# Cross-attention and low-rank FFN on one core: the batch loops of all five engines written out

**Profiler page.** The page is one execution under the profiler, slowest core; times in us unless marked ns, Lnnn a source line. Parts: engine busy times, 40 slices in busy tenths (PEclk is TensorE's granted clock), DMA queues, the critical chain, the costliest instruction groups (busy, mean ns, idle before and its releaser), DMA issues. The chain is left out here.

```text
span 1084.7 us, 23225 instructions
## 1 busy us (share of the span) xinstructions
PE 1019.2 (94%) x7952; PEld 770.6 (71%) x7952; DVE 643.0 (59%) x1720; ACT 681.2 (63%) x1353; POOL 531.2 (49%) x435
## 2 busy tenths in 40 slices
PE   5899999999998999999899999999677999999998
PEld 4677777777776777777677777776455777777776
DVE  4445556556654655665465566546574777777775
ACT  3457666666765666676566667665544667766665
POOL 1154665576565557656555765666731212222220
PEclk9899999999999999999999999999888999999999
DMA  6300110201111020111102012002402111222211
GB/s 238 111 2 1 40 40 31 89 2 53 66 40 43 31 89 2 50 69 40 43 31 89 2 50 69 2 1 96 120 15 63 59 40 57 77 77 77 77 39 39
DMA packets 33713, 58.58 MB, mean 54 GB/s; under 512 B 5699, under 2 KB 6211, under 8 KB 33477
## 3 DMA queue, kind: packets, MB, share of 16 engines
q1 hardware_dynamic: 33604, 57.17, 15.8%
HBM read 40.39 MB, written 16.78 MB: 53 GB/s over the span
## 5 line engine op out<-in xcount | busy, mean ns | idle before, releaser
L694 DVE CUSTOM_DVE_ANT_0 score_ps<-score_ps,causal_add 128x128 f32<-128x128 f32 (+3 forms) x512 | 234.5, 527 | 103.2 <-PE score_ps L916 102.8
L556 ACT ACTIVATE turned<-ring 128x512 f32<-128x512 f32 (+1 forms) x256 | 135.5, 568 | 221.4 <-PE ring L923 221.2
L471 POOL TENSOR_TENSOR fold<-probs 128x1024 f32<-128x1024 f32 (+1 forms) x126 | 178.7, 1428 | 165.4 <-ACT probs L566 165.1
L566 ACT ACTIVATE probs<-score_ps,shift 128x128 f32<-128x128 f32 (+3 forms) x512 | 234.4, 552 | 4.2 <-DVE shift L694 4.2
L923 PE MATMUL ring<-ident,probs 128*128 128x128 f32 x1280 | 180.8, 278 | 6.9 <-DVE xnT L679 3.9
L923 PEld LDWEIGHTS ring<-ident,probs 128*128 128x128 f32 x1280 | 141.7, 140 | 43.4 <-issue 19.7
L471 POOL TENSOR_TENSOR fold<-fold 128x512 f32<-128x512 f32 (+1 forms) x94 | 137.4, 1462 | 5.4
L685 DVE COPY turned<-ring 128x512 f32<-128x512 f32 (+1 forms) x96 | 62.1, 646 | 119.7 <-PE ring L923 117.9
L1181 DVE TENSOR_TENSOR hT<-gelu,hT 128x512 fp32r<-128x512 f32 x128 | 103.6, 829 | 35.0 <-ACT hT L1165 34.3
L1158 ACT ACTIVATE gelu<-psf,b1c 128x512 f32<-128x512 f32 x128 | 88.3, 690 | 45.0 <-PE psf L1253 42.9
L1289 PE MATMUL psf<-hT,wkT 128*128 128x512 f32 x384 | 110.9, 404 | 4.1 <-DVE hT L1181 3.9
(11 more groups left out here) (125 smaller groups left out, 1372.7 us busy)
## 6 DMA issues: line engine op xcount, KB each, us to landing
vc<-in_ctx_dram SPq DMA_DIRECT2D x8, 1024.0 KB, 5.3
xbuf<-in_x_dram SPq DMA_DIRECT2D x8, 1024.0 KB, 5.4
xres<-in_x_dram SPq DMA_DIRECT2D x8, 1024.0 KB, 5.4
x_scratch<-xres SPq DMA_DIRECT2D x32, 256.0 KB, 2.0
vc<-x_scratch SPq DMA_DIRECT2D x32, 256.0 KB, 2.7
out_dram<-result SPq DMA_DIRECT2D x32, 256.0 KB, 2.2
probs<-in_L_xattn_Wk_dram SPq DMA_DIRECT2D x1, 1024.0 KB, 7.7
probs<-in_L_xattn_Wq_dram SPq DMA_DIRECT2D x1, 1024.0 KB, 7.9
```

Of the source, the lines that this page charges most:

```text
L471: pool.tensor_tensor(out, in0, in1, ALU.add).then_inc(done, 1)
L556: nc.scalar.activation(turned[:, (slot - 1) % 2, j, 0:width], bank(kind, ("t", slot, j))[:, 0:width], ACT.Copy).then_inc(leaves(kind, ("t" ...
L566: done = nc.scalar.activation(probs[:, par, h, c0:c1], score_ps[:, h, c0:c1], ACT.Exp, scale=-1.0, bias=shift[:, par, h, i:i + 1])
L694: done = nc.vector.tensor_tensor_reduce(out=score_ps[:, h, c0:c1], in0=score_ps[:, h, c0:c1], in1=causal_add[:, S - (c1 - c0):S], scale=1. ...
```

**Timings so far.**

- Median of three runs: 1087.53 us
- Profiled execution: own time, span: 1086.51 us, 1084.7 us
- TensorE matmul busy: 1019.2 us (94%)
- ScalarE busy: 681.2 us (63%)
- VectorE busy: 643.0 us (59%)
- GpSimd busy: 531.2 us (49%)
- Granted TensorE clock, mean: 0.984 of full speed

**Computes.**

```python
# x, ctx: (8, 512, 512) float32; 16 heads of 32; causal
def xattn(q, k, v):
    qh, kh, vh = heads(q @ Wq.T + bq), heads(k @ Wk.T + bk), heads(v @ Wv.T + bv)
    scores = einsum('bhqd,bhkd->bhqk', qh, kh) / sqrt(32)
    attn = softmax(where(tril, scores, -inf))
    return merge(einsum('bhqk,bhkd->bhqd', attn, vh)) @ Wo.T + bo

def ffn(x):                       # U1 512x128, V1 128x2048, U2 2048x128, V2 128x512
    return gelu((x @ U1) @ V1 + b1) @ U2 @ V2 + b2

x = x + xattn(layernorm(x), ctx, ctx)
x = x + ffn(layernorm(x))
```

**Change tried.** Every loop over batches becomes a loop of the program that writes the kernel: each engine gets a straight list of instructions, with constants as semaphore counts and addresses. Work, order and buffers are those of before.

```diff
-        def steps(eng, step):
-
+        def unrolled(step):
             step(0, "first")
-            with eng.Fori(0, (B - 2) // 2) as pair:
-                step(pair * 2 + 1, "mid", 1)
-                step(pair * 2 + 2, "mid", 0)
+            for b in range(1, B - 1):
+                step(b, "mid", b % 2)
             step(B - 1, "last")
...
-            steps(sp, step)
+            unrolled(step)
...
-            steps(pool, step)
+            unrolled(step)
...
-            steps(act, step)
+            unrolled(step)
...
-            steps(dve, step)
+            unrolled(step)
...
-            steps(pe, step)
+            unrolled(step)
...
-            with sp.Fori(0, B - 1) as j:
+            for j in range(0, B - 1):
                 step(j, False)
             step(B - 1, True)
...
-            with pool.Fori(1, B - 1) as j:
+            for j in range(1, B - 1):
...
-            with act.Fori(1, B - 1) as j:
+            for j in range(1, B - 1):
...
-            with dve.Fori(1, B - 1) as j:
+            for j in range(1, B - 1):
...
-            with pe.Fori(1, B - 1) as j:
+            for j in range(1, B - 1):
                 step(j, False)
             step(B - 1, True)
```

**After the run.** Run time stayed within half a per cent, down by 0.35%.

The kernel after takes 1083.39 us (median of eleven runs, 1080.95 to 1085.28) against 1086.93 us before, a ratio of 0.9965 with a 95% interval of 0.9955 to 0.9975: 3.5 us less. The profiled execution took 1082.57 us, with a span of 1080.6 us against 1084.7. Matmul busy time is as before (1018.4 us against 1019.2), and so are the other engines' busy times.

The account below looks back on a forecast made before the run. TensorE was taken to bound attention, and TensorE with the elementwise engines feeding it the FFN phase. 1087.5 us less 7.1 us for two jumps gave 1080.4 us; predicted 1080.5 us, range 1077 to 1084.

Parts of the forecast that it names:

- TensorE's two backward jumps in the attention phase: Pair loop of the attention phase: 7.1 us hang on them, from six batches' 566.74 us against 559.68 jump-free.
- the FFN loop's turns cost nothing: FFN loop: a step's first matmuls follow the previous output products without idle time, so six turns give about nothing.
- TensorE still has work queued: FFN loop: reason given for turns giving about nothing; work remains when the jump is made, later stalls being VectorE's.
- the register arithmetic and the other engines' jumps don't show: Other engines: register arithmetic comes off beside a busy TensorE and should not show; no size given.
- the sum: Whole kernel: 1087.5 us less 7.1 us for the two attention jumps gives 1080.4 us.
- The way to the other side: Six middle batches: TensorE out of instructions once each, about 3.5 us apiece, 21 us, giving 1101 us; slower had chance 0.04.

**Why the prediction held in its mechanism and was too high in its gain.**

**What made the kernel faster: TensorE's two backward jumps in the attention phase.** The prediction read their price off the trace, 7.1 us, as the time by which six middle batches exceeded six without a jump. That is what went: the middle batches took 566.74 us before and 559.97 us after. With TensorE's attention program alone written out, everything else looped, they took 559.20 us and the kernel 1081.09 us against 1087.57 us; with everything written out but that one program it took 1088.14 us, and both stalls were there again. The other programs brought no gain that the runs show.

The Trainium skill ("Runtime: NRT & Kernel Launch", section "Instruction fetch mechanics") says that fetching ahead is sequential, and that a taken branch whose target is not in the engine's window has to wait until that is fetched. The trace agrees: around the first turn the instruction queue q8 moved two blocks of 16 KB in 8 us and TensorE stood still for 2.21 us and then for another 1.00 us, both times with no event of another engine to explain it; with the program written out it had no such stall between 142.83 and 702.80 us. That q8 is TensorE's is read from the runs: at that place only q8 moved where TensorE alone was looped, and it did not move where TensorE alone was straight.

**That the FFN loop's turns cost nothing was right.** With the FFN phase alone written out the ratio was 1.0011 (0.9997 to 1.0025). The reason given, that TensorE still has work queued, was not tested. The traces offer another: from 950 to 1050 us, about three steps, the looped FFN phase fetched no instruction at all, where the straight one fetched three blocks for TensorE and three for the other engines. So the body of this loop was run again without a fetch, which fits a turn without a stall; which of the two reasons holds is not shown.

**That the register arithmetic and the other engines' jumps don't show was right.** With only TensorE's attention program straight, the other four still jumped and fetched at the turns, and the middle batches were not longer than after the whole change. TensorE's own register arithmetic is not part of the gain either: a middle batch without a jump took 93.28 us looped (141.96 to 235.24) and 93.27 us straight (142.83 to 236.10).

**The step that failed is the sum: 1087.5 less 7.1, with nothing put back.** The whole change was timed twice, and the gain was 3.5 us (1086.93 to 1083.39) and 4.8 us (1087.57 to 1082.81), about half to two thirds of the forecast. The 1083.39 us lies inside the range of 1077 to 1084 us, but only 0.6 us below its upper end: the width of the range held it, not the sum. The prediction took the longer program to be free everywhere outside of the jumps.
- One term that it left out is shown. At the end of the kernel, from the last output products on, 6.25 us became 7.32 us, and 7.18 us in a second trace of the same kernel, with a block of instructions fetched in the last 2 us. With VectorE's FFN loop put back the fetch was gone and the end took 6.28 us; with SyncE's put back it stayed at 7.17 us. This is 0.9 to 1.1 us. Neither TensorE, VectorE nor SyncE was later there. The last store was: it landed 3.0 to 3.1 us after its issue in the four traces with the fetch, and 2.0 to 2.1 us after it in the four without. In the four with the fetch, the store's last two or three packets moved behind the block of instructions. That the block held them up fits this and is not shown.
- A smaller one is possible: the FFN phase took 247.73 and 248.01 us in the two traces where all engines loop it, and 248.02 to 248.69 us in the four where all five have it straight. The two groups all but touch, and no run shows a cause.
- The rest is not settled by the runs. With the end's 1.0 us taken off, the sum would give 6.1 us, and the 1.3 to 2.6 us between that and the measured gains stay open. The times point to the end once more: with TensorE's attention straight, the two kernels without the late fetch gained 6.5 us (that program alone straight) and 6.0 us (all straight but VectorE's FFN loop), and those with it 3.5 and 4.8 us (the whole change) and 3.8 us (all straight but SyncE's FFN loop). Some of their intervals overlap, and the gap is wider than the 1 us that the traces show.
- Scatter between executions blurs the traces. From the trace of the kernel before to that of the kernel after, the start lost 0.87 us and the last batch 0.44 us. Over all eight traces the start runs from 141.96 to 144.44 us and the last batch from 121.96 to 123.86 us, also between kernels whose programs there are the same. The kernel before has the earliest start of the eight: the granted clock in its first 40 us was 0.91 of full speed, against 0.83 with the same attention programs and the FFN phase straight (start 143.72 us). The other starts lie in the order of this clock: 142.09 to 143.56 us in the four traces at 0.87, and 143.72 to 144.44 us in the three at 0.83.

**The way to the other side that the prediction priced, TensorE out of instructions once in each middle batch for 21 us, did not happen.** The straight program had no stall without a releaser in its six middle batches. What the longer program shows in its place is one late fetch at the end, with an end 0.9 to 1.1 us later.

**What to carry to other kernels.**

In this kernel a loop's turn cost what the engine that bounds the stage, TensorE, lost there. So look for idle time without a releaser at the top of the body on that engine, and write out that engine's program alone. Here this gave 6.5 us, and writing out the other nine programs gave nothing on top; the whole change measured 3.5 and 4.8 us. The Trainium skill ("Runtime: NRT & Kernel Launch", section "Instruction fetch mechanics") says that kernels prefer full unrolling where it is possible. Here the kernel with one program straight was not slower than the fully straight one (ratios 0.9938 against 0.9965 and 0.9953), so what had to go was the two jumps that stalled TensorE, and no other.

**What had not been expected of the hardware.**

The jumps in the attention phase made TensorE fetch blocks that the straight program did not fetch. The queue q8, taken for TensorE's as said above, moved 58 blocks of 16 KB (0.95 MB) with TensorE's attention straight and the FFN phase looped, 69 the other way round, and 63 both with all looped and with all straight. So the two jumps in the attention phase cost five or six fetches, and the FFN loop saved as many: the equal counts before and after hide two effects.

```profile
q8 instruction: 58, 0.95, 0.4%
```
```profile
q8 instruction: 69, 1.13, 0.4%
```

The first is TensorE's attention program alone written out, the second the FFN phase alone (page, part 3: queue, packets, MB, share).

And an instruction fetch beside the last store went with a later end: in the four traces that have it the kernel ended 0.9 to 1.1 us later, with TensorE, VectorE and SyncE on time and only the store's landing late. It goes with VectorE's FFN program written out, but that alone does not bring it: the FFN phase written out with the attention looped did not have it (end 6.24 us). Where the program's end falls among the blocks may decide it; that placing was not varied.
